# Expert outputs of a graph and mixture-of-experts kernel: gated rows added onto the output by accumulating indirect DMAs, with expert tiles listed in seven stages

## The diff under test

Every slot row is two words longer and holds its gate and its node number. The sums of a block are stored to the output as soon as they are ready. Each tile is multiplied by its gates, and two accumulating indirect DMAs add its 256 rows onto the output, each tile waiting for those of the tile before. The gather and the joins are gone, as are the stores of tiles. Each expert has a single region, so that only the last stage has tiles that are not full: 54 tiles. Blocks 0 to 2 are routed ahead of the tiles, and lists are made seven times: after blocks 1 to 6, and once more after block 6 for the rest. Slots in front of each region are filled from the last block by 12 more scatters, in place of the filling with zeros.

```diff
-WAVES = ((0, 4), (4, 7))
-WAVE_OF = [w for w, (b0, b1) in enumerate(WAVES) for b in range(b0, b1)]
-REGIONS = [(b1 - b0) * BN + TT for b0, b1 in WAVES]
-SLOTS_AT = [EXPERTS * sum(REGIONS[:w]) for w in range(len(WAVES) + 1)]
-WAVE_TILES = [(2 * (b1 - b0) * BN + EXPERTS * (TT - 1)) // TT for b0, b1 in WAVES]
-TILES_AT = [sum(WAVE_TILES[:w]) for w in range(len(WAVES) + 1)]
 ...
+ROUTED_FIRST = 3
+ROUTED = NB * 2 * BN - 2 * (NW * P - N_NODES)
+def full_tiles(slots):
+    return -(-(slots - EXPERTS * (TT - 1)) // TT)
+AFTER = [1] + list(range(2, NB)) + [NB - 1]
+STAGES = len(AFTER)
+TILES_AT = [0] + [full_tiles((b + 1) * 2 * BN) for b in AFTER[:-2]] + [full_tiles(ROUTED)]
+TILES_AT += [(ROUTED + EXPERTS * (TT - 1)) // TT]
 NT = TILES_AT[-1]
-LAST_STAGE, SPACING, PICKS = 12, 5, 4
+LONGEST = max(TILES_AT[i + 1] - TILES_AT[i] for i in range(STAGES))
+LAST_STAGE, SPACING = 12, 7
 ...
+SPARE = TT
+REGION = SPARE + NW * P
+JUNK = EXPERTS * REGION
+SPARE_WINDOWS = SPARE // P
+JUNK_ROWS = (SPARE_WINDOWS * EXPERTS + 2) * P
+SLOT_ROWS = JUNK + JUNK_ROWS
 ...
+    return SPACING * (b - ROUTED_FIRST) - 2
 ...
-            def store_tile(j):
-                sp.wait_ge(og_set, j + 1)
-                if j >= 1:
-                    sp.wait_ge(expert_out, 16 * j)
-                w = max(w for w in range(len(WAVES)) if TILES_AT[w] <= j)
-                n = j - TILES_AT[w]
-                sp.dma_start(expert_rows[w][n * TT:(n + 1) * TT, :].rearrange("(p s) d -> p (s d)", s=2), og[j % 2]).then_inc(expert_out, 16)
 ...
+            def after_sums(b):
+                sp.wait_ge(sums_set, b + 1)
+                if b + 2 < NB:
+                    load_x(sp, b + 2, xblk[b % 2], xblk_in[b % 2])
+                store_block(b)
 ...
+            def open_stage(i):
+                sp.wait_ge(lists_set, i + 1)
+                for par in (0, 1):
+                    sp.wait_ge(scattered[par], 16 * 2 * BW * ((AFTER[i] + 2 - par) // 2))
+                if i == STAGES - 1:
+                    sp.wait_ge(spares_out, 16 * SPARE_WINDOWS * EXPERTS)
+
+            def load_tile(j):
+                if j in TILES_AT:
+                    open_stage(stage_of(j))
+                row = sp.value_load(start_list[0:1, j:j + 1], min_val=0, max_val=JUNK - TT)
+                if j >= 2:
+                    sp.wait_ge(xt_ps, j - 1)
+                    sp.wait_ge(meta_set, 2 * j - 2)
+                sp.nop(nofuse=True)
+                sp.dma_start(xg[j % 2], slot_rows[bass.ds(row, TT), :].rearrange("(p s) d -> p (s d)", s=2)).then_inc(xg_in[j % 2], 16)
 ...
-            def pick_rows(n):
-                b, t = n // BW, n % BW
-                if n >= PICKS:
-                    pool.wait_ge(joined, n - PICKS + 1)
-                for r in range(2):
-                    pool.indirect_dma_start(picked[n % PICKS][:, r * DIM:(r + 1) * DIM], None, expert_rows[WAVE_OF[b]],
-                                            bass.IndirectOffsetOnAxis(ap=picked_at[:, (b * 2 + r) * BW + t:(b * 2 + r) * BW + t + 1], axis=0)
-                                            ).then_inc(picked_in[n % PICKS], 16)
-
-            for b in range(NB):
-                scatter_rows(b)
-            for w, (b0, b1) in enumerate(WAVES):
-                pool.wait_ge(picks_set, w + 1)
-                pool.wait_ge(expert_out, 16 * TILES_AT[w + 1])
-                for n in range(b0 * BW, b1 * BW):
-                    pick_rows(n)
 ...
+            def scatter_rows(b, which):
+                if which[0] == 0:
+                    pool.wait_ge(pos_set, b + 1)
+                for n in which:
+                    pool.indirect_dma_start(slot_rows, bass.IndirectOffsetOnAxis(ap=pos_int[:, b * 2 * BW + n:b * 2 * BW + n + 1], axis=0),
+                                            yn[b % 2][:, n * RW:(n + 1) * RW], None).then_inc(scattered[b % 2], 16)
+            def scatter_spares(which):
+                if which[0] == 0:
+                    pool.wait_ge(spares_set, 1)
+                for n in which:
+                    t = n // EXPERTS
+                    pool.indirect_dma_start(slot_rows, bass.IndirectOffsetOnAxis(ap=spare_int[:, n:n + 1], axis=0),
+                                            yn[(NB - 1) % 2][:, t * RW:(t + 1) * RW], None).then_inc(spares_out, 16)
+            def add_tile(j):
+                if j in TILES_AT:
+                    pool.wait_ge(stored, 32 * (AFTER[stage_of(j)] + 1))
+                pool.wait_ge(og_set, 2 * j + 2)
+                if j >= 1:
+                    pool.wait_ge(joined, 32 * j)
+                for s in range(2):
+                    pool.indirect_dma_start(out, bass.IndirectOffsetOnAxis(ap=name_of[j % 4][:, s:s + 1], axis=0),
+                                            og[j % 2][:, s * DIM:(s + 1) * DIM], None, compute_op=ALU.add).then_inc(joined, 16)
+            for b in range(ROUTED_FIRST):
+                scatter_rows(b, range(2 * BW))
+            todo = []
+            for b in range(ROUTED_FIRST, NB):
+                for n in range(0, 2 * BW, 3):
+                    todo.append((first_tile_of(b) + 10 - 2 + n // 3, scatter_rows, b, range(n, min(n + 3, 2 * BW))))
+            for n in range(0, SPARE_WINDOWS * EXPERTS, 3):
+                todo.append((first_tile_of(NB - 1) + 10 - 2 + 5 + n // 3, scatter_spares, None, range(n, n + 3)))
+            for j in range(NT):
+                for when, do, b, which in todo:
+                    if when == j:
+                        do(*((b, which) if b is not None else (which,)))
+                add_tile(j)
 ...
-                    act.activation(yn[b % 2][:, t * DIM:(t + 1) * DIM], token_row(b * BW + t), ACT.Identity,
+                    act.activation(yn[b % 2].rearrange("p (r t c) -> p r t c", r=2, c=RW)[:, :, t, 0:DIM],
+                                   token_row(b * BW + t).unsqueeze(1).to_broadcast([P, 2, DIM]), ACT.Identity,
                                    bias=shift3[b % 2][:, t:t + 1], scale=rstd[b % 2][:, t:t + 1]).then_inc(p3_yn, 1)
 ...
+            def gate_bias(j, e):
+                act.wait_ge(meta_set, 2 * j + 2)
+                if j >= 2:
+                    act.wait_ge(og_set, 2 * j - 2)
+                act.nop(nofuse=True)
+                for s in range(2):
+                    act.activation(gated_bias[j % 2][:, s * DIM:(s + 1) * DIM], eb3[:, bass.ds(e * DIM, DIM)], ACT.Copy,
+                                   scale=gate_of[j % 4][:, s:s + 1]).then_inc(bias_set, 1)
 ...
+                link(dve.tensor_copy(rows[:, :, :, NAME], names[:, b * BW:(b + 1) * BW].unsqueeze(1).to_broadcast([P, 2, BW])))
+                dve.wait_ge(p3_e2_out, b + 1)
+                link(dve.tensor_scalar_add(one(6), e2, 1.0))
+                link(dve.reciprocal(one(5), one(6)))
+                link(dve.tensor_copy(rows[:, 0, :, GATE:GATE + 1], one(5)))
+                link(dve.tensor_tensor(rows[:, 1, :, GATE:GATE + 1], one(5), e2, ALU.mult))
 ...
+            def lists_dve(i):
+                t0, nt, E1 = TILES_AT[i], TILES_AT[i + 1] - TILES_AT[i], EXPERTS - 1
                 end = running[:, :, BW:BW + 1].rearrange("p e o -> p (e o)")
+                link(dve.scalar_tensor_tensor(tiles_i, end, float(TT - 1 if i == STAGES - 1 else 0), region_base, ALU.add, ALU.subtract))
                 link(dve.tensor_single_scalar(tiles_i, tiles_i, 8, ALU.arith_shift_right))
+                link(dve.tensor_copy(tiles_n, tiles_i))
+                link(dve.tensor_tensor(tiles_n, tiles_n, tiles_done, ALU.subtract))
+                link(dve.tensor_copy(taken[:, 1:EXPERTS + 1], tiles_n))
                 for e in range(1, EXPERTS):
+                    link(dve.tensor_tensor(taken[:, e + 1:e + 2], taken[:, e + 1:e + 2], taken[:, e:e + 1], ALU.add))
+                link(dve.tensor_single_scalar(taken[:, 1:EXPERTS + 1], taken[:, 1:EXPERTS + 1], float(nt), ALU.min))
+                link(dve.tensor_tensor(not_done, tiles_done, taken[:, 0:EXPERTS], ALU.subtract))
+                link(dve.scalar_tensor_tensor(edges2[:, 0, :], not_done, float(TT), region_base, ALU.mult, ALU.add))
+                link(dve.tensor_copy(edges2[:, 1, :], end))
+                link(dve.tensor_tensor(edge_step, edges2[:, :, 1:EXPERTS], edges2[:, :, 0:E1], ALU.subtract))
+                link(dve.tensor_tensor(tiles_done, not_done, taken[:, 1:EXPERTS + 1], ALU.add))
                 over = beyond[:, 0:nt * E1].rearrange("p (i e) -> p i e", e=E1)
+                over2 = beyond2[:, 0:2 * nt * E1].rearrange("p (w i e) -> p w i e", w=2, e=E1)
+                of, row, at = tile_of[:, 0:nt], tile_row[:, 0:nt], tile_at[:, 0:2 * nt].rearrange("p (w i) -> p w i", w=2)
+                link(dve.scalar_tensor_tensor(over, row.unsqueeze(2).to_broadcast([P, nt, E1]), 1.0 / TT,
+                                              taken[:, 1:EXPERTS].unsqueeze(1).to_broadcast([P, nt, E1]), ALU.mult, ALU.is_ge))
                 link(dve.tensor_reduce(of.unsqueeze(2), over, AX.X, ALU.add))
+                for w in range(2):
```

(150 more changed lines are left out.)

120 lines of the change are left out of this document (41 added, 79 removed).

## What the kernel has to compute

```python
# x: (6250, 256) f32, 200000 edges sorted by dst
x = x + gat(layernorm(x), edges)            # 4 heads of 64, softmax over each node's edges, plus bias
n = layernorm(x)                            # from here: the part that the change touches
rh = relu(n @ router_w1 + router_b1)        # (6250, 128)
logits = softmax(rh @ router_w2 + router_b2)  # 6 experts
top_w, top_i = top_k(logits, 2)
gate = softmax(top_w)
h1 = relu(n @ expert_w1[e] + expert_b1[e])  # for the two chosen experts e of each node
h2 = relu(h1 @ expert_w2[e] + expert_b2[e])
o  = h2 @ expert_w3[e] + expert_b3[e]
out = x + gate[0] * o[top_i[0]] + gate[1] * o[top_i[1]]
```

## The kernel as it stood

| What | Value |
|---|---|
| Time, median of 3 | 2693.95 us (2690.97 to 2697.66) |
| Profiled execution: its time, and its span | 2700.43 us, 2698.7 us |
| Granted TensorE clock, mean over the span | 0.892 |
| TensorE busy in the span | 2090.3 us (77%) |
| VectorE, ScalarE, GpSimd busy | 1701.2, 970.7, 1694.6 us |
| TensorE busy in 2500 to 2540 us | 40.00 of 40 us, granted clock 1.00 |
| TensorE busy in 2660 to 2698 us | 0 of 38 us |
| Expert tile loads, each 256 KB | 59, median 2.8 us to landing |
| Scatters to slots and gathers of expert rows | 98 and 98, median 2.4 and 3.1 us to landing |
| Bias adds at the end of a tile | 59, from 2263.0 to 2630.6 us |

### One profiled run, no edit

One profiled execution on the slowest core, in us unless ns is written; L12 is line 12 of the kernel. 1 busy time (PEld: TensorE's weight loads), 2 busy tenths in 40 slices (PEclk: granted clock), 3 DMA queues, 4 the chain that ended last, 5 costly groups with the idle time before them and its releaser, 6 DMA issues. The chain is left out here.

```text
span 2698.7 us, 64223 instructions
## 1 busy us (share of the span) xinstructions
PE 2090.3 (77%) x16928; PEld 1594.7 (59%) x16929; DVE 1701.2 (63%) x5311; ACT 970.7 (36%) x3028; POOL 1694.6 (63%) x1794
## 2 busy tenths in 40 slices
PE   5557778787778887888888888888888646998980
PEld 4445556555556665566666666666666435887870
DVE  5545556566666766676777777777777754542343
ACT  3423223333333333333334334444444433533430
POOL 1167777777777777777777777777777171241145
PEclk9878888888888988999999999999999758999995
DMA  4674433333333333333333343343333233343354
GB/s 155 184 185 109 109 108 108 108 108 109 108 108 108 108 109 109 109 108 108 108 109 109 108 108 108 108 109 109 109 108 105 72 113 119 102 137 116 115 186 140
DMA packets 163328, 314.22 MB, mean 116 GB/s; under 512 B 41760, under 2 KB 89598, under 8 KB 163200
## 3 DMA queue, kind: packets, MB, share of 16 engines
q0 software_dynamic: 84960, 235.58, 31.6%
q1 hardware_dynamic: 66560, 73.55, 8.5%
q10 hardware_dynamic: 11712, 4.01, 0.6%
HBM read 264.41 MB, written 50.19 MB: 117 GB/s over the span
## 5 line engine op out<-in xcount | busy, mean ns | idle before, releaser
L691 POOL DMA_INDIRECT arena<-node_rows,column_data x1568 | 1486.9, 948 | 576.3 <-issue 476.0
L1045 PE MATMUL bank<-arena 128*128 128x260 f32 x3904 | 1054.8, 418 | 1.0 <-DVE arena L1423 1.0
L1045 PEld LDWEIGHTS bank<-arena 128*128 128x128 f32 x3904 | 780.4, 209 | 202.2 <-DVE arena L1423 84.8
L1423 DVE SCALAR_TENSOR_TENSOR arena<-bank,arena 128x512 f32<-128x512 f32 x976 | 664.8, 685 | 0.4 <-issue 0.4
L1390 DVE TENSOR_TENSOR_SCAN scan_ring<-flag_ring,bank 32x128 f32<-32x128 f32 x244 | 99.5, 408 | 475.7 <-PE bank L1093 459.3
L1378 DVE TENSOR_TENSOR arena<-bank,col_ring 128x512 f32<-128x512 f32 x488 | 326.0, 668 | 16.1 <-ACT col_ring L805 16.1
L854 ACT ACTIVATE arena<-bank 128x1024 bf16<-128x1024 bf16 x244 | 249.9, 1024 | 220.8 <-PE bank L1067 220.8
L847 ACT ACTIVATE acc<-acc,keep x976 | 260.6, 338 | 188.6 <-DVE acc L1458 126.5
L1067 PE MATMUL bank<-ident_b,arena 128*128 128x128 bf16 x1952 | 210.9, 237 | 88.5 <-DVE arena L1378 84.7
L818 ACT ACTIVATE score_ring<-arena 128x32 f32 x244 | 63.0, 258 | 583.9 <-SPq L581 475.6
L718 POOL DMA_INDIRECT slot_rows<-arena x98 | 105.5, 1076 | 183.9 <-DVE arena L1557 155.8
(11 more groups left out here) (229 smaller groups left out, 1956.4 us busy)
## 6 DMA issues: line engine op xcount, KB each, us to landing
arena<-node_rows,column_data POOLq DMA_INDIRECT x1568
arena<-slot_rows SPq DMA_DIRECT2D x59, 256.0 KB, 2.8
expert_rows<-arena SPq DMA_DIRECT2D x59, 256.0 KB
node_rows<-acc SPq DMA_DIRECT2D x7, 910.0 KB, 10.4
arena<-in_x SPq DMA_DIRECT2D x7, 768.0 KB, 4.7
column_data<-in_x SPq DMA_DIRECT2D x7, 768.0 KB, 5.1
out_dram<-acc SPq DMA_DIRECT2D x7, 768.0 KB
ew<-in_L_ffn_expert_w SPq DMA_DIRECT2D x18, 256.0 KB
```

The lines of the kernel that those rows point to most:

```text
L691: pool.indirect_dma_start(raw(g % SLOTS)[:, j * ROW:(j + 1) * ROW], None, node_rows, bass.IndirectOffsetOnAxis(ap=idx_tab[:, g * TILES + j ...
L1045: last = pe.matmul(bank[6 + v % 2][:, 0:ROW], onehot32(v)[:, j * P:(j + 1) * P], weighted(v)[:, j * ROW:(j + 1) * ROW], start=(j == 0), st ...
L1423: dve.scalar_tensor_tensor(parts[:, q, 0:HEAD_DIM], weight[:, q, :].to_broadcast([P, 2 * HEADS, HEAD_DIM]), CAP, rows[:, q, 0:HEAD_DIM], A ...
```

## Forecast, written ahead of the run

TensorE was taken to set the pace once tiles run, with GpSimd's chain about equal. Savings of 33 us (start), 21 us (tiles) and 62 us (tail), 116 us, less 30 us for waits, left 86 us: 2608 us, range 2572 to 2665 us.

## On the chip

Faster: a run takes 1.1% less time than it did.

The change makes the kernel 1.1% faster: 2662.98 us (2661.57 to 2666.7) against 2692.82 us, a ratio of 0.9889 with a 95% interval of 0.9871 to 0.9906. That is 29.8 us, where 86 us were forecast; the time lies inside the forecast range, just under its upper end of 2665 us. The profiled execution of the kernel after has a span of 2661.7 us, 37.0 us less than before; 6.3 us of that is the graph part, which the change does not touch (first sum of block 0 at 2118.9 us after, 2125.2 us before), and 30.7 us is the expert part.

What follows compares the result with a forecast made beforehand.

Steps and rivals of the forecast that it cites:

- the serial tail: From last bias add to the end: 68 us become one gated add and accumulating DMAs, about 6 us; 62 us saved.
- The earlier start: Ahead of the tiles: first large product may follow block 2's routing, near 2216 instead of 2248.7 us, 33 us earlier.
- the 30 us allowed for new waits: Among the tiles: allowance for loads waiting on VectorE, its lists for each block, and GpSimd's own chain.
- 21 us of TensorE's work on the tiles: Tile stretch: five fewer tiles save 28 us, one more block routed among them costs 7 us.
- the time of an adding indirect DMA on GpSimd: GpSimd's chain: 0.96 us busy per issue; a tile takes 5 to 6 us, some 6.5 us with three scatters.
- The landing: End of each accumulating DMA: 3 to 4 us estimated, against 2.41 us after issue for a plain scatter.
- the loads: Tile inputs: a load waits until VectorE has read gates and names of the tile two before; no separate size.
- the 116 us that the forecast had ahead of its allowance: Expert part: savings of start 33 us, tiles 21 us and tail 62 us, before 30 us for new waits.

## Looking back

### Why the direction was right and the size wrong

**The main cause of the gain is the serial tail, as forecast.** Before, two gathers and two multiply-adds for each of 21 windows stood behind the last tile, 68.1 us from the last bias add to the end, with TensorE idle. After, 16.1 us stand there. The kernel before, with only those gathers and joins left out, took 2644.4 us in place of 2692.6 us. So 48.2 us came from this alone, more than the whole change's 29.8 us; all the rest of the change costs 18.4 us net.

**The tail was mis-sized by 10 us.** The forecast took 6 us for what replaces it, one gated add and one pair of adding DMAs. A pair does take 5.6 us to its landing (1.84 us to the second DMA, 3.8 us to land). But when the last tile is ready, the pair of the tile before is only just being issued (2645.8 us), so one period of 6.3 us stands ahead of it. Behind it, from 2657.8 us to the end at 2661.7 us, 3.9 us pass in which the trace shows no engine and no DMA at work. With 0.2 us until that earlier pair goes out, these make the 16.1 us.

**The earlier start held for the first product, not for the first output.** The forecast let the tiles follow the third block's routing, 33 us sooner. From the end of the graph part the first large matrix product came 33 us sooner (2209.0 - 2118.9 = 90.1 us in place of 2248.5 - 2125.2 = 123.3 us), which is the forecast number. The first finished tile came only 23.3 us sooner, since TensorE waited 8.0 us for its next input. With four input buffers it comes 104.1 us behind the first sum in place of 114.5 us, and those 10 us are back.

**The step that failed is the 30 us allowed for new waits.** The forecast saved 21 us of TensorE's work on the tiles (five fewer, one more block routed between them), which leaves 346.6 of the 367.6 us between first and last output. Measured were 412.2 us, so 65.6 us were lost there, 36 us more than allowed. With the start's 10 us and the tail's 10 us that is, but for rounding, the missing 55 us (86 us forecast less the 30.7 us that the two profiles show for the expert part). The 65.6 us are of two kinds. In 48.2 us TensorE stood still more than before (69.2 us in place of 20.9 us). The other 17.4 us are work that did not get shorter: it fell from 346.7 to 343.0 us, by 3.6 us where 21 us were forecast, mostly because products ran at a lower clock. So the waits took 18 us more than the 30 us allowed, and 17 us went to a cost for which the forecast had no term.

The waits were sized wrong in two places. First, the time of an adding indirect DMA on GpSimd: it was taken as 0.96 us, as for a plain one, and only its landing was lengthened. The trace has 1.54 us busy at the least and 1.59 us in the mean, and 3.7 us at the least and 3.9 us in the median to landing, so a tile needs 6.4 us alone and 7.6 us with three scatters between, against the 5 to 6 us and 6.5 us of the forecast and TensorE's 5.62 us. The landing was forecast at 3 to 4 us, and that held. With plain writes in place of the adding ones the kernel took 2626.3 us, 36.7 us less; with only the wait for the tile before relaxed, by adding odd tiles to a second buffer, 2645.6 us, 17.4 us less. So about half of what adding costs is the wait for the tile before. The other half is, by difference, GpSimd's own longer time and what else hangs on the longer landing; no run took GpSimd's time away alone.

Second, the loads. The forecast names that a load waits until VectorE has read the gates of the tile two before, but gave it no number. VectorE does that reading behind the placing of a block, behind its lists (11.9 us for two), and behind a wait for rows to land. TensorE waited 70.5 us for loads in the changed kernel, against 19.7 us in the tiles of the kernel before. With four input buffers in place of two, and the loads held until the first three blocks' sums are stored, it again waited 19.7 us, and the kernel took 2628.1 us, 34.9 us less.

**The two are coupled, not one behind the other.** Plain writes and four buffers together gave 2574.5 us, 88.5 us less, 16.9 us more than the two alone sum to: where one wait is cured, the other takes up part of the time. That is 118.2 us under the kernel before, against the 116 us that the forecast had ahead of its allowance (start 33.0 us, tiles 33.6 us and tail 54.1 us by the profiles, against 33, 21 and 62). So the forecast's gains were there, in sum, and the waits hid them. Since plain writes leave the adding out, this run bounds what can be won and is no kernel to use. A rival, that the main loss is GpSimd's order, which puts a block's scatters ahead of a finished tile, fell: with the scatters one tile later the kernel took 2655.3 us, only 7.7 us less.

**Part of the loss is TensorE's clock.** Between first and last output the granted clock, of which 1.00 is the level of 2.4 GHz and 0.50 that of 1.2 GHz, was 0.94 in the mean in place of 0.98, and after a stop of 11.75 us sixteen products took 5.99 us, against 3.62 us in an unbroken run. The large products were busy 219.3 us for 944 before and 216.1 us for 864 after, 0.232 and 0.250 us each, so an estimated 15 us (864 x 0.018 us) of the 17.4 us are theirs. With plain writes and four buffers together, TensorE hardly stopped: the clock was 0.98, those 864 products were busy 201.6 us, 0.233 us each, and the work between first and last output was 324.5 us, 22 us shorter than before. No run changed the clock by itself; the forecast had no term for it.

Two sections of the page "DMA: Bandwidth & Descriptors" of the Trainium skill bear on the adding DMAs. Its section "Anatomy of one DMA — SWDGE (gpsimd) path" has a fit of 2.0 us plus bytes / 436e3 us for a DMA from GpSimd; for 128 KB that gives an estimate of 2.3 us. The plain writes agree (2.4 us at the least, 2.7 us in the median), the adding ones do not (3.7 us at the least, 3.9 us in the median); here the measurement decides. Its section "Two DMAs through the same engine are not ordered" says that only the completion semaphore orders one such DMA behind another, whatever the queue; no run here shows a lost addition, as each kernel that adds waits for that semaphore on every target.

What stays open: how the 48.2 us of standing still divide between GpSimd's chain and the late loads can't be given as two numbers, since the two hide each other. The lists' part in the late loads was read from the timeline, and no run took the lists away.

### What to carry to other kernels

When work is moved off a tail into a loop, cost the loop anew for every engine and every queue, not only for the one that set its pace: here GpSimd's chain of 6.4 to 7.6 us a tile replaced TensorE's 5.62 us. When a buffer gets a second reader (here gates and names beside the transposes), the slower of the two frees it; if that reader stands behind long or waiting work in its engine's order, the buffer needs more copies. Losses in waits that feed each other do not add: test them together as well as one at a time.

### What the runs showed of the hardware

An indirect DMA of 128 rows of 1 KB to DRAM that adds takes GpSimd 1.54 us at the least and 1.59 us in the mean, where a plain one with the same addresses and the same data takes 0.96 us and 0.99 us. From issue it lands in 3.7 us at the least and 3.9 us in the median, in place of 2.4 and 2.7 us. Another target does not change GpSimd's time (1639 and 1638 ns in the mean). The pause between two of them is 0.30 us for either kind. Behind a stop of TensorE of 11.75 us, sixteen products of 128x256 took 5.99 us in place of 3.62 us.
